# Expert page pairs of a gated attention and mixture-of-experts layer: from DMA transposes to plain 2 KB loads turned on TensorE

## The chip, the cores and the metric

The kernel runs on one core of one Trainium2 chip. A core has TensorE (PE in the profile, its weight loads are PEld), VectorE (DVE), ScalarE (ACT), GpSimd (POOL) and SyncE (SP), which here only issues transfers, and 16 DMA engines. The metric is the device time of one execution in microseconds, lower is better.

## The reference

x is [8, 512, 256]. Each row is normalised, an attention over channels runs on each of the 8 batches, and a gate made of a mixture of experts multiplies it:

```python
xn = _layernorm(x, axis=-1)
s = attention(xn, Wq, Wk, Wv, Wo)            # scores are [256, 256] per batch, over channels
scores = softmax(xn @ gate_weight.T)         # 32 experts in 8 groups; 3 groups, then 6 experts are chosen
def body(acc, ws):
    ew1, ew2, ew3, ce = ws                   # [128,256], [256,128], [128,256], weight of each row
    h = silu(x @ ew1.T) * (x @ ew3.T)
    return (acc + ce[:, None] * (h @ ew2.T), None)
shared = silu(x @ sw1.T) * (x @ sw3.T) @ sw2.T
return x + s * silu(y + shared)
```

## The kernel before

**First phase, batch by batch.** For each of the 8 batches the kernel computes the attention, the shared expert and the router. VectorE's `place` gives each of a batch's 24 x 128 (row, chosen expert) entries a slot number in a DRAM buffer `slots_d`; 128 slots are a page, and each page belongs to one expert. GpSimd scatters the normalised rows there with indirect DMAs (L436, 24 a batch, the same list `slot_at` serves the later gather). A row in a slot is 1 KB: 256 fp16 high parts and 256 fp16 low parts of the scaled values, for products of fp32 accuracy in three fp16 matmuls.

**Second phase, pair by pair.** There are 224 pages, so 112 page pairs (`PAIRS`). `in_steps` writes out each engine's order by hand: in step s each stage handles pair s plus its lead. A pair goes through these stages:

- `load_slots` (L360, SP): one DMA transpose per pair brings the 256 rows to SBUF with channels on partitions; 6 pairs deep (`DEEP`). It waits until PE's `hidden` has used the buffer six pairs ago.
- `hidden` (L760, PE): 12 fp16 matmuls of 256 columns, for both pages.
- `silu` (L594, ACT), then `hidden_rows` (L1062, DVE): the gated hidden rows, fp32.
- `turn_hidden` (L770, PE): two fp32 transposes; `turned_hidden` (L609, ACT) makes the fp16 high part, `low_hidden` (L1067, DVE) the low part.
- `expert_out` (L780, PE): 6 matmuls of 256 columns; `evict` (L616, ACT); `store_y` (L364, SP) writes the result over the pair's slots.

**The combining, behind it.** 192 gathers (L454, POOL), two per step, fetch for 128 rows at a time the result of one of their six experts, and wait for the stores of the pages they may read. `sums` (L1043, DVE) adds them with weights onto the shared expert's rows, 26 steps behind (`BEHIND`); every third step a tile of 128 rows ends with `gate` (L603, ACT) and `finish` (L1051, L1056, DVE) and SP loads the shared rows (L372), loads x (L379) and stores the output (L385).

A semaphore wait stands ahead of each stage, and every engine's queue is in order: what waits blocks all that stands behind it.

Of the kernel before, what the change touches and what calls it, by code (L numbers as in the profile page):

```python
# [86 lines left out]
def gated_attention_moe(nc, x, wq, wk_, wvT, wo, gwT, wexp, sw13T, sw2T, out):  # L87
    with ExitStack() as ctx:
        def sb(name, shape, dt=F32):
            return ctx.enter_context(nc.sbuf_tensor(name, shape, dt))  # L90
# [9 lines left out]
        slots16_d = slots_d.bitcast(F16)  # L100
# [33 lines left out]
        ident = sb("ident", [P, P])  # L134
        tri = sb("tri", [P, P], BF16)
# [14 lines left out]
        xT = part(0, RING * H).bitcast(F16).rearrange("p (k c n) -> p k c n", k=DEEP, c=2 * HC)  # L150
# [3 lines left out]
        hT_e = [part(at + 2 * P * k, 2 * P).bitcast(F16).rearrange("p (s h n) -> p s h n", s=2, h=2) for k in range(2)]  # L154
        at += 4 * P
        assert at <= work.shape[1]

# [23 lines left out]
        slot_at = sb("slot_at", [P, GATHERS], I32)  # L181
        wk = sb("wk", [P, GATHERS])
# [18 lines left out]
        acc = sb("acc", [P, 2, H])  # L201
# [7 lines left out]
        s_const = sem("s_const")  # L209
        s_w = sem("s_w")  # L210
# [52 lines left out]
        s_eab_ps, s_ehT_ps, s_ey_ps = (sem(n) for n in ("s_eab_ps", "s_ehT_ps", "s_ey_ps"))  # L263
        s_esilu, s_eh = (sem(n) for n in ("s_esilu", "s_eh"))
# [19 lines left out]
        def raw_weights(b):  # L284
            return w_all[:, (b + 1) * (EB * WEXP):(b + 2) * (EB * WEXP)].rearrange("p (e c) -> p e c", e=EB)

# [15 lines left out]
        def _(sp):  # L302
# [50 lines left out]
            def rows_of_pair(p):  # L353
                return slots_d[p * (2 * P):(p + 1) * (2 * P), :].rearrange("(h p) c -> p h c", p=P)

            def load_slots(p):
                k = p % DEEP
                if p >= DEEP:
                    sp.wait_ge(s_eab_ps, p - DEEP + 1)
                sp.dma_start_transpose(xT[:, k], slots16_d[p * (2 * P):(p + 1) * (2 * P), :]).then_inc(s_slot[k], 16)  # L360

            def store_y(p):
                sp.wait_ge(s_ey, p + 1)
                sp.dma_start(rows_of_pair(p), y_e[:, p % DEEP, :].rearrange("p (h c) -> p h c", h=2)).then_inc(  # L364
                    s_store[p % DEEP], 16)
# [21 lines left out]
            in_steps((store_y, -2, PAIRS), (load_slots, DEEP, PAIRS), (load_shared, -BEHIND + DEEP, GATHER_PAIRS),  # L387
# [6 lines left out]
        def _(pool):  # L394
# [65 lines left out]
        def _(act):  # L460
# [144 lines left out]
            def turned_hidden(p):  # L605
                if p >= 2:
                    act.wait_ge(s_ey_ps, p - 1)
                act.wait_ge(s_ehT_ps, p + 1)
                act.activation(hT_e[p % 2][:, 0].rearrange("p h n -> p (h n)"), ps[:, 4 + p % 2, 0:2 * P],  # L609
                               ACT.Copy).then_inc(s_ehThi, 1)  # L610

            def evict(p):
                if p >= DEEP:
# [3 lines left out]
            in_steps((silu, 1, PAIRS), (gate, -BEHIND, GATHER_PAIRS), (turned_hidden, 0, PAIRS),  # L617
                     (evict, -1, PAIRS))
# [3 lines left out]
        def _(pe):  # L622
# [114 lines left out]

            pe.wait_ge(s_tables, 16)
# [12 lines left out]

            def hidden(p):
                pe.wait_ge(s_slot[p % DEEP], p // DEEP * 16 + 16)
                if p >= 2:
                    pe.wait_ge(s_eh, p - 1)
                for h in range(2):
                    at = weights_at(2 * p + h)
                    for k in range(HC):
                        for n, (x_low, w_low) in enumerate(SHARED):
                            mm = pe.matmul(ps[:, 2 + p % 2, h * 2 * I:(h + 1) * 2 * I], xT[:, p % DEEP, x_low * HC + k, h * P:(h + 1) * P],  # L760
                                           w16[:, bass.ds(at + (w_low * WEXP + k * 2 * I), 2 * I)],
                                           start=(n == 0 and k == 0), stop=(n == 2 and k == HC - 1))
                mm.then_inc(s_eab_ps, 1)

            def turn_hidden(p):
                pe.wait_ge(s_eh, p + 1)
                if p >= 2:
                    pe.wait_ge(s_ehT, p - 1)
                for h in range(2):
                    mm = pe.transpose(ps[:, 4 + p % 2, h * P:(h + 1) * P], h_e[p % 2][:, h, :], ident[:])  # L770
                mm.then_inc(s_ehT_ps, 1)

            def expert_out(p):
# [3 lines left out]
                for h in range(2):  # L777
                    at = weights_at(2 * p + h)
                    for n, (h_low, w_low) in enumerate(SHARED):
                        mm = pe.matmul(ps[:, 6 + p % 2, h * H:(h + 1) * H], hT_e[p % 2][:, h_low, h, :],  # L780
# [3 lines left out]
            in_steps((turn_hidden, 0, PAIRS), (expert_out, -1, PAIRS), (hidden, 2, PAIRS))  # L784
# [3 lines left out]
        def _(dve):  # L788
# [78 lines left out]
            def place(b):  # L867
# [46 lines left out]
                dve.tensor_scalar(slot_at[:, b * BATCH_ROWS:(b + 1) * BATCH_ROWS].rearrange("p (t k) -> p t k", k=TOP_K),  # L914
                                  top8[:, :, 0:TOP_K], -1.0, None, ALU.add).then_inc(s_slots, 1)
# [103 lines left out]
            dve.tensor_copy(tile_row[:], tile_i[:])  # L1019
            dve.memset(first[:], 0.0)  # L1020
# [44 lines left out]
            def low_hidden(p):  # L1065
                dve.wait_ge(s_ehThi, p + 1)
                dve.tensor_tensor(hT_e[p % 2][:, 1].rearrange("p h n -> p (h n)"), ps[:, 4 + p % 2, 0:2 * P],  # L1067
                                  hT_e[p % 2][:, 0].rearrange("p h n -> p (h n)"), ALU.subtract).then_inc(s_ehT, 1)
            in_steps((sums, -BEHIND, GATHER_PAIRS), (hidden_rows, 1, PAIRS), (low_hidden, 0, PAIRS))
# [34 lines left out]
```

## Time and profile before

| | |
|---|---|
| device time, 3 runs | 656.84 us median (655.83 to 658.23) |
| the profiled execution, own time | 657.49 us |
| its span | 655.7 us |
| mean granted TensorE clock | 0.928 of full |
| busy: PE, DVE, ACT, POOL | 518.9, 433.9, 311.0, 380.2 us |
| DMA | 174.69 MB, mean 266 GB/s |

The span is the time from the first to the last instruction; the device time has 1.8 us more around it. Busy time is a sum over both phases, which have different limits: the first phase ends near 296 us, the second fills the rest.

### The profile page before, as it was taken

The page shows a single profiled execution, that of the slowest core. Times are in us where ns is not written, and L with a number is a line of the kernel's source. Part 1 is how long each engine was busy: PE and PEld are TensorE (multiplying, and loading weights), DVE is VectorE, ACT ScalarE, POOL GpSimd, SP SyncE. Part 2 cuts the span into 40 slices and gives each one's busy share as a digit, 9 for nine tenths or more (in the row PEclk, how much of TensorE's full clock was granted, in tenths as well). Part 3 has the DMA queues.
Part 4 walks back from the last instruction along what each step waited for, and adds up shares of the span by engine and source line. Part 5 has one row for each costly group of instructions (what it writes and reads, how often), then busy time and mean ns, then how long its engine had stood idle before and what let it go on. Part 6 is the DMA issues. An engine that isn't in the chain of part 4 may idle for free.

```text
span 655.7 us, 12537 instructions
## 1 busy us (share of the span) xinstructions
PE 518.9 (79%) x3308; PEld 384.3 (59%) x3308; DVE 433.9 (66%) x1380; ACT 311.0 (47%) x626; POOL 380.2 (58%) x401
## 2 busy tenths in 40 slices
PE   7779888888888898606999987887878787887750
PEld 7467766575766675405877655565555564555440
DVE  6997989888888969811333565665665564665584
ACT  5546565655656465412555544444444334444340
POOL 1077767676767677770005576566656565665674
PEclk8969899888888899976999999999988989999995
DMA  9999995939493442669999999999999999999993
GB/s 318 418 392 403 326 389 163 387 133 389 152 349 129 173 173 105 232 97 162 236 230 219 271 307 297 278 314 282 310 263 274 272 294 265 314 290 290 278 364 121
DMA packets 216514, 174.69 MB, mean 266 GB/s; under 512 B 128770, under 2 KB 201218, under 8 KB 215554
## 3 DMA queue, kind: packets, MB, share of 16 engines
q1 hardware_dynamic: 192514, 108.30, 64.3%
q0 software_dynamic: 18432, 50.36, 23.1%
q10 hardware_dynamic: 5504, 15.24, 6.4%
q8 instruction: 34, 0.56, 0.3%
q14 instruction: 30, 0.25, 0.1%
HBM read 52.20 MB, written 92.27 MB: 220 GB/s over the span
## 4 chain that ended last, share of the span: by engine, by line
PE 27%; DVE 26%; DMA 24%; SPq 10%; issue 5%; POOL 5%; ACT 1%; DVEq 0%; POOLq 0%; ACTq 0%
DMA out<-early 12%; PE ps L760 9%; DMA work<-slots_d 8%; SPq L360 6%; PE ps L675 4%; POOL slots_d L436 4%; PE ps L667 4%; DVE w_all L966 4%; PE ps L659 3%; DMA early<-ysh_d 3%; PE ps L780 3%; SPq L379 2%; SPq L364 2%; DVE acc L1043 2%; DVE stats L800 1%
## 5 line engine op out<-in xcount | busy, mean ns | idle before, releaser
L454 POOL DMA_INDIRECT early<-slots_d,slot_at x192 | 187.1, 974 | 166.1 <-PE ps L770 59.0
L760 PE MATMUL ps<-w_all,work 128*128 x1344 | 178.2, 280 | 62.1 <-DMA work<-slots_d 59.5
L760 PEld LDWEIGHTS ps<-w_all,work 128*128 128x128 f16 x1344 | 115.9, 100 | 118.7 <-issue 94.9
L436 POOL DMA_INDIRECT slots_d<-early,slot_at x96 | 95.8, 998 | 63.8 <-DVE slot_at L914 29.9
L594 ACT ACTIVATE work<-ps 128x256 f32<-128x256 f32 x112 | 42.9, 383 | 155.8 <-PE ps L760 151.9
L436 POOL DMA_INDIRECT slots_d<-work,slot_at x96 | 95.2, 991 | 36.8 <-issue 28.0
L780 PE MATMUL ps<-w_all,work 128*128 x672 | 94.6, 278 | 1.2 <-DVE work L1067 1.2
L1062 DVE SCALAR_TENSOR_TENSOR work<-ps,work 128x256 f32<-128x256 f32 x112 | 47.0, 420 | 64.8 <-ACT work L594 64.8
L1043 DVE SCALAR_TENSOR_TENSOR acc<-early,wk,acc 128x256 f32<-128x256 f32 x160 | 77.1, 482 | 7.6 <-DMA early<-slots_d,slot_at 4.3
L616 ACT ACTIVATE early<-ps 128x512 f32<-128x512 f32 x112 | 66.6, 595 | 23.0 <-PE ps L780 21.4
L780 PEld LDWEIGHTS ps<-w_all,work 128*128 128x128 f16 x672 | 62.2, 99 | 18.4 <-issue 10.5
L1043 DVE SCALAR_TENSOR_TENSOR acc<-early,wk 128x256 f32<-128x256 f32 x32 | 15.5, 484 | 66.7 <-DMA early<-ysh_d 66.4
L1067 DVE TENSOR_TENSOR work<-ps,work 128x256 f16<-128x256 f32 x112 | 46.8, 418 | 12.4 <-ACT work L609 12.4
L659 PE MATMUL ps<-early,work 128*128 128x256 f32 x128 | 38.7, 456 | 18.6 <-ACT work L479 18.6
L770 PE MATMUL ps<-ident,work 128*128 128x128 f32 x224 | 45.9, 288 | 5.2 <-DVE work L1062 4.9
L675 PE MATMUL ps<-work,early 128*128 128x256 f32 x128 | 36.4, 449 | 12.7 <-ACT work L561 12.7
L667 PE MATMUL ps<-xnT,sw 128*128 128x512 f16 x192 | 44.1, 379 | 1.0 <-issue 1.0
L659 PEld LDWEIGHTS ps<-early,work 128*128 128x128 f32 x128 | 28.3, 228 | 27.3 <-ACT work L479 22.1
L609 ACT ACTIVATE work<-ps 128x256 f16<-128x256 f32 x112 | 42.1, 376 | 1.8 <-PE ps L770 1.3
L675 PEld LDWEIGHTS ps<-work,early 128*128 128x128 f32 x128 | 28.4, 227 | 18.8 <-ACT work L561 14.0
L675 PE MATMUL ps<-early,work 128*128 128x256 f32 x128 | 33.5, 409 | 2.4 <-DVE work L960 2.4
L770 PEld LDWEIGHTS ps<-ident,work 128*128 128x128 f32 x224 | 26.8, 145 | 13.7 <-DVE work L1062 11.0
(148 smaller groups left out, 694.9 us busy)
## 6 DMA issues: line engine op xcount, KB each, us to landing
slots_d<-early SPq DMA_DIRECT2D x112, 256.0 KB
slots_d<-pad SPq DMA_DIRECT2D x7, 3072.0 KB, 17.0
w_all<-in_wexp ACTq DMA_DIRECT2D x7, 1536.0 KB
slots_d<-work SPq DMA_DIRECT2D x1, 5120.0 KB, 19.0
s_all<-in_x SPq DMA_DIRECT2D x8, 512.0 KB, 6.0
ysh_d<-work ACTq DMA_DIRECT2D x8, 512.0 KB, 6.2
early<-ysh_d SPq DMA_DIRECT2D x32, 128.0 KB
early<-in_x SPq DMA_DIRECT2D x32, 128.0 KB
```

What stands on the lines that cost most here:

```text
L436: pool.indirect_dma_start(slots_d[:, :], bass.IndirectOffsetOnAxis(ap=slot_at[:, at:at + 1], axis=0), split[b % XN_RING][:, t, :], None).t ...
L454: pool.indirect_dma_start(gath[:, at % GATH_RING, :], None, slots_d[:, :], bass.IndirectOffsetOnAxis(ap=slot_at[:, rank_of(at):rank_of(at) ...
L616: act.activation(y_e[:, p % DEEP, :], ps[:, 6 + p % 2, :], ACT.Copy).then_inc(s_ey, 1)
L659: mm = pe.matmul(ps[:, bank, m * H:(m + 1) * H], lhs[:, k, m * P:(m + 1) * P], rhs[:, k, :], start=(k == 0), stop=(k == HC - 1))
L667: mm = pe.matmul(ps[:, 4 + 2 * m + w, :], sw13[:, w_low, w, k, m * P:(m + 1) * P], xnT16[:, x_low, k, :], start=(n == 0 and k == 0), stop= ...
L675: mm = pe.matmul(ps[:, bank + n, t * H:(t + 1) * H], lhs[:, k, at:at + P], rhs[:, k, :], start=(k == 0), stop=(k == HC - 1))
L760: mm = pe.matmul(ps[:, 2 + p % 2, h * 2 * I:(h + 1) * 2 * I], xT[:, p % DEEP, x_low * HC + k, h * P:(h + 1) * P], w16[:, bass.ds(at + (w_l ...
L770: mm = pe.transpose(ps[:, 4 + p % 2, h * P:(h + 1) * P], h_e[p % 2][:, h, :], ident[:])
L780: mm = pe.matmul(ps[:, 6 + p % 2, h * H:(h + 1) * H], hT_e[p % 2][:, h_low, h, :], w16[:, bass.ds(at + (w_low * WEXP + HC * 2 * I), H)], s ...
L1043: dve.scalar_tensor_tensor(acc[:, k, :], gath[:, at % GATH_RING, :], wk[:, rank_of(at):rank_of(at) + 1], ysh_l[k] if at % TOP_K == 0 else ...
L1062: dve.scalar_tensor_tensor(h_e[p % 2], up(p)[:, :, 1, :], 1.0 / (X_UP * W_UP), silu_e[p % 2], ALU.mult, ALU.mult).then_inc(s_eh, 1)
L1067: dve.tensor_tensor(hT_e[p % 2][:, 1].rearrange("p h n -> p (h n)"), ps[:, 4 + p % 2, 0:2 * P], hT_e[p % 2][:, 0].rearrange("p h n -> p (h ...
```

## The change

It touches the second phase, and one step of the first.

- **Loads.** `load_slots` is a plain DMA: partition p receives slots 2p and 2p+1 of the pair, 2 KB in one piece. `store_y` writes in the same form. SP issues the load ahead of the store in each step and waits for PE's new stage instead of `hidden`.
- **Slot numbers.** So that each page still holds one expert's rows, `place` rewrites each slot number (in-page place doubled, plus the page's parity): five more small VectorE instructions per batch.
- **Turning.** `turn_rows` (PE) transposes the pair in eight fp16 transposes of 128 x 128 into one PSUM bank; `copy_turned` (ACT) copies the 128 x 1024 fp16 values to one of three SBUF buffers, which `hidden` reads.
- **Hidden halves.** `turned_hidden` leaves ScalarE; VectorE's `split_hidden` makes both halves (a cast, then the subtraction), in three buffers.
- **Leads.** `SOON` = 3 and `LATE` = 2: `turn_rows` runs 5 steps ahead, `hidden` 3 (was 2), `expert_out` 2 behind (was 1). Gathers wait for one pair more. VectorE's `sums` stand last in a step, no longer first. The last pair has one page, since at most 223 pages are in use.

```diff
             def load_slots(p):
                 k = p % DEEP
                 if p >= DEEP:
-                    sp.wait_ge(s_eab_ps, p - DEEP + 1)
-                sp.dma_start_transpose(xT[:, k], slots16_d[p * (2 * P):(p + 1) * (2 * P), :]).then_inc(s_slot[k], 16)
+                    sp.wait_ge(s_eT_ps, p - DEEP + 1)
+                sp.dma_start(slot[:, 2 * k:2 * k + 2, :].rearrange("p h c -> p (h c)"), rows_of_pair(p)).then_inc(s_slot[k], 16)
...
-            in_steps((store_y, -2, PAIRS), (load_slots, DEEP, PAIRS), (load_shared, -BEHIND + DEEP, GATHER_PAIRS),
+            in_steps((load_slots, DEEP + 2, PAIRS), (store_y, -1 - LATE, PAIRS), (load_shared, -BEHIND + DEEP, GATHER_PAIRS),
...
-                ahead = at // 2 + 20
+                ahead = at // 2 + 18 + SOON
                 if at % 2 == 0:
-                    pool.wait_ge(s_eab_ps, min(ahead + 1, PAIRS))
+                    pool.wait_ge(s_eab_ps, min(ahead + 2, PAIRS))
...
+            def copy_turned(p):
+                if p >= 3:
+                    act.wait_ge(s_eab_ps, p - 2)
+                act.wait_ge(s_eT_ps, p + 1)
+                act.activation(x_halves[p % 3], turned_pair(p), ACT.Copy).then_inc(s_eT, 1)
...
-            in_steps((silu, 1, PAIRS), (gate, -BEHIND, GATHER_PAIRS), (turned_hidden, 0, PAIRS),
-                     (evict, -1, PAIRS))
+            in_steps((evict, -LATE, PAIRS), (copy_turned, SOON + 2, PAIRS), (silu, SOON, PAIRS), (gate, -BEHIND, GATHER_PAIRS))
...
+            def turn_rows(p):
+                if p >= 2:
+                    pe.wait_ge(s_eT, p - 1)
+                pe.wait_ge(s_slot[p % DEEP], p // DEEP * 16 + 16)
+                for low in range(2):
+                    for c in range(HC):
+                        for h in range(pages_in(p)):
+                            at = ((low * HC + c) * 2 + h) * P
+                            mm = pe.transpose(turned_pair(p)[:, at:at + P], slot16[:, 2 * (p % DEEP) + h, low, c * P:(c + 1) * P],
+                                              ident16[:])
+                mm.then_inc(s_eT_ps, 1)
...
-            in_steps((turn_hidden, 0, PAIRS), (expert_out, -1, PAIRS), (hidden, 2, PAIRS))
+            in_steps((turn_hidden, 0, PAIRS), (expert_out, -LATE, PAIRS), (turn_rows, SOON + 2, PAIRS), (hidden, SOON, PAIRS))
...
+                dve.tensor_scalar(in_page[:], in_order[:], P - 1, 1, ALU.bitwise_and, ALU.logical_shift_left)
+                then(dve.tensor_scalar(page_odd[:], in_order[:], 7, 1, ALU.logical_shift_right, ALU.bitwise_and))
+                dve.tensor_tensor(in_page[:], in_page[:], page_odd[:], ALU.bitwise_or)
+                then(dve.tensor_scalar(in_order[:], in_order[:], -2 * P, None, ALU.bitwise_and))
...
+            def split_hidden(p):
+                if p >= 3:
+                    dve.wait_ge(s_ey_ps, p - 2)
+                dve.wait_ge(s_ehT_ps, p + 1)
+                dve.tensor_copy(hT_e[p % 3][:, 0].rearrange("p h n -> p (h n)"), ps[:, 4 + p % 2, 0:2 * P]).then_inc(s_ehThi, 1)
+                dve.wait_ge(s_ehThi, p + 1)
...
-            in_steps((sums, -BEHIND, GATHER_PAIRS), (hidden_rows, 1, PAIRS), (low_hidden, 0, PAIRS))
+            in_steps((split_hidden, 0, PAIRS), (hidden_rows, SOON - 1, PAIRS), (sums, -BEHIND, GATHER_PAIRS))
```

PE's order in the middle of the second phase, before: the last four of the six output matmuls (L780; the two transposes of L770 stand ahead of them), then the next pair's `hidden` (L760). REGISTER_ALU rows compute the expert's weight address, each ISA row sets it for the matmuls behind it.

```order
1524 L780 ISA
1525 L780 MATMUL ps<-w_all,work 128x256 x2
1526 L780 ISA
1527 L780 MATMUL ps<-w_all,work 128x256
1528 L760 REGISTER_ALU [waits s_eh,s_slot4]
1529 L760 REGISTER_ALU
1530 L760 ISA
1531 L760 MATMUL ps<-w_all,work 128x256 x2
```

The same place after (L805 is `expert_out`, L773 `turn_rows`, L785 `hidden`):

```order
1510 L805 ISA
1511 L805 MATMUL ps<-w_all,work 128x256 x2
1512 L805 ISA
1513 L805 MATMUL ps<-w_all,work 128x256
1514 L773 MATMUL ps<-ident,work 128x128 [waits s_slot3,s_eT]
1515 L773 MATMUL ps<-ident,work 128x128 x7
1516 L785 REGISTER_ALU [waits s_eh,s_eT]
1517 L785 REGISTER_ALU
1518 L785 ISA
1519 L785 MATMUL ps<-w_all,xnT 128x256 x2
```

Eight transposes of 128 columns now stand between the output matmuls and `hidden`, and the wait for a transfer (s_slot) has moved from `hidden` to them.

SP's queue over three steps, before:

```order
247 L364 DMA slots_d<-early 128x2x256 [waits s_ey]
248 L360 DMA_TRANSPOSE work<-slots_d 128x4x256 [waits s_eab_ps]
249 L364 DMA slots_d<-early 128x2x256 [waits s_ey]
250 L360 DMA_TRANSPOSE work<-slots_d 128x4x256 [waits s_eab_ps]
251 L372 DMA early<-ysh_d 128x256 [waits s_acc]
252 L364 DMA slots_d<-early 128x2x256 [waits s_ey]
253 L360 DMA_TRANSPOSE work<-slots_d 128x4x256 [waits s_eab_ps]
254 L379 DMA early<-in_x 128x256 [waits s_o]
255 L385 DMA out<-early 128x256 [waits s_o]
```

and after (L375 the load, L379 the store, L386 the shared rows, L393 x, L399 the output):

```order
244 L375 DMA work<-slots_d 128x512 [waits s_eT_ps]
245 L379 DMA slots_d<-early 128x512 [waits s_ey]
246 L375 DMA work<-slots_d 128x512 [waits s_eT_ps]
247 L379 DMA slots_d<-early 128x512 [waits s_ey]
248 L386 DMA early<-ysh_d 128x256 [waits s_acc]
249 L375 DMA work<-slots_d 128x512 [waits s_eT_ps]
250 L379 DMA slots_d<-early 128x512 [waits s_ey]
251 L393 DMA early<-in_x 128x256 [waits s_o]
252 L399 DMA out<-early 128x256 [waits s_o]
```

The number of issues is the same; the transposes are gone, and the load stands ahead of the store.

## Rows read from the trace of the kernel before

**Rows 1.** Windows: busy us per engine (x instructions), PEclk, DMA share, GB/s

```profile
16.00:33.00 17.00, 12.56 (x64) 8.14 (x62) 15.73 (x70) 8.96 (x15) 0.22 (x1) 0.99 1.03 418
...
320.00:350.00 30.00, 30.00 (x265) 23.67 (x264) 9.83 (x26) 16.32 (x39) 0.96 (x1) 1.00 1.09 227
...
430.00:480.00 50.00, 40.80 (x316) 26.77 (x315) 29.20 (x74) 21.72 (x53) 31.05 (x32) 1.00 1.17 292
```

**Rows 2.** Chain that ended last: start us, us, what (PE's `hidden`)

```profile
321.56 1.33 PE ps L760 x12
...
358.14 1.38 PE ps L760 x12
```

**Rows 3.** Waits in 380 to 600 us: waiter <- releaser, total us, times, longest

```profile
DVE acc L1043 <- DMA early<-ysh_d: 54.1, 23, 4.6
POOL early L454 <- DMA slots_d<-early: 46.9, 43, 2.7
PE ps L760 <- DMA work<-slots_d: 32.3, 32, 2.3
```

**Rows 4.** Timeline of SP's queue, three steps: start us, us, what

```profile
409.52 0.43 SPq L364 DMA_DIRECT2D slots_d<-early  x1
409.99 1.42 SPq L360 DMA_TRANSPOSE work<-slots_d  x1
...
412.09 2.58 SPq L360 DMA_TRANSPOSE work<-slots_d  x1
...
415.82 1.26 SPq L360 DMA_TRANSPOSE work<-slots_d  x1
...
418.23 0.43 SPq L364 DMA_DIRECT2D slots_d<-early  x1
```

**Rows 5.** Timeline of PE, first phase: start us, us, what

```profile
96.24 1.04 PE L634 MATMUL ps<-ident,early 128*128 128x128 f32 x8
97.11 1.89 PE L659 MATMUL ps<-work,early 128*128 128x256 f32 x8
...
113.89 0.22 PE L653 MATMUL ps<-sel,ones 128*128 128x128 bf16 x1
113.94 0.22 PE L654 MATMUL ps<-sel,tri 128*128 128x128 bf16 x1
```

**Rows 6.** Groups of instructions: busy us, mean ns, idle before

```profile
L1043 DVE SCALAR_TENSOR_TENSOR acc<-early,wk,acc 128x256 f32<-128x256 f32 x160 | 77.1, 482 | 7.6 <-DMA early<-slots_d,slot_at 4.3
L1062 DVE SCALAR_TENSOR_TENSOR work<-ps,work 128x256 f32<-128x256 f32 x112 | 47.0, 420 | 64.8 <-ACT work L594 64.8
L914 DVE TENSOR_SCALAR slot_at<-top 128x24 int32<-128x24 f32 x8 | 1.4, 178 | 0.3
L616 ACT ACTIVATE early<-ps 128x512 f32<-128x512 f32 x112 | 66.6, 595 | 23.0 <-PE ps L780 21.4 <-issue 1.5
L594 ACT ACTIVATE work<-ps 128x256 f32<-128x256 f32 x112 | 42.9, 383 | 155.8 <-PE ps L760 151.9 <-DVE work L1062 3.9
L485 ACT ACTIVATE work<-early 128x1024 f16<-128x1024 f32 x4 | 4.2, 1049 | 0.0
```

**Rows 7.** Waits in 30 to 295 us, as in rows 3

```profile
POOL slots_d L436 <- DVE slot_at L914: 29.9, 1, 29.9
DVE work L960 <- ACT work L530: 9.0, 5, 2.2
```

**Rows 8.** Timeline and chain: second phase's first load and matmuls, last `hidden`, last gathers

```profile
295.99 3.73 DMA work<-slots_d
...
300.31 5.30 PE L760 MATMUL ps<-w_all,work 128*128 x24 [20.26 <-DMA work<-slots_d]
...
627.88 1.47 PE L760 MATMUL ps<-w_all,work 128*128 x12
629.86 1.06 POOL L454 DMA_INDIRECT early<-slots_d,slot_at  x1 [0.30 <-DVE acc L1043]
...
646.73 0.94 POOL L454 DMA_INDIRECT early<-slots_d,slot_at  x1 [0.30 <-issue]
```

More of the change, by code:

```diff
@@ L65 @@
 BEHIND = 4 * DEEP + 2
+SOON, LATE = 3, 2
+LAST_PAGES = 1
 SLOTS = SLOT_TILES * P
@@ L68, with pages_in @@
 WARM = 28
+def pages_in(p):
+    return LAST_PAGES if p == PAIRS - 1 else 2
 def registers(nc, engine, table, at, n, most):
@@ L149, in gated_attention_moe @@
         mx, nmx, rsum, rinv = (sb(n, [P, HC]) for n in ("mx", "nmx", "rsum", "rinv"))
-        xT = part(0, RING * H).bitcast(F16).rearrange("p (k c n) -> p k c n", k=DEEP, c=2 * HC)
+        slot = part(0, RING * H, RING)
+        slot16 = part(0, RING * H).bitcast(F16).rearrange("p (k s c) -> p k s c", k=RING, s=2)
         at = RING * H
@@ L153, in gated_attention_moe @@
         at += 8 * I
-        hT_e = [part(at + 2 * P * k, 2 * P).bitcast(F16).rearrange("p (s h n) -> p s h n", s=2, h=2) for k in range(2)]
-        at += 4 * P
+        hT_e = [part(at + 2 * P * k, 2 * P).bitcast(F16).rearrange("p (s h n) -> p s h n", s=2, h=2) for k in range(3)]
+        at += 6 * P
         assert at <= work.shape[1]
+        x_halves = [xnT16[:, k].rearrange("p c n -> p (c n)") for k in range(2)] + [
+            sw13[:, 0].rearrange("p w c n -> p (w c n)")]
+        xT = [v.rearrange("p (c n) -> p c n", c=2 * HC) for v in x_halves]
         gath = early[:, 0:GATH_RING * H].rearrange("p (k c) -> p k c", k=GATH_RING)
@@ L181, in gated_attention_moe @@
         slot_at = sb("slot_at", [P, GATHERS], I32)
+        in_order, in_page, page_odd = (sb(n, [P, BATCH_ROWS], I32) for n in ("in_order", "in_page", "page_odd"))
         wk = sb("wk", [P, GATHERS])
@@ L262, in gated_attention_moe @@
         s_slot = sems("s_slot", DEEP)
-        s_eab_ps, s_ehT_ps, s_ey_ps = (sem(n) for n in ("s_eab_ps", "s_ehT_ps", "s_ey_ps"))
-        s_esilu, s_eh = (sem(n) for n in ("s_esilu", "s_eh"))
+        s_eT_ps, s_eab_ps, s_ehT_ps, s_ey_ps = (sem(n) for n in ("s_eT_ps", "s_eab_ps", "s_ehT_ps", "s_ey_ps"))
+        s_eT, s_esilu, s_eh = (sem(n) for n in ("s_eT", "s_esilu", "s_eh"))
         s_ehThi, s_ehT, s_ey = (sem(n) for n in ("s_ehThi", "s_ehT", "s_ey"))
@@ L750, in weights_at @@
                 return ((word >> (16 * (n // 3) + FIELD * (n % 3))) & (E - 1)) * (2 * WEXP)
+            def turn_rows(p):
[9 more added lines that the diff above has]
+                mm.then_inc(s_eT_ps, 1)
             def hidden(p):
-                pe.wait_ge(s_slot[p % DEEP], p // DEEP * 16 + 16)
+                pe.wait_ge(s_eT, p + 1)
                 if p >= 2:
                     pe.wait_ge(s_eh, p - 1)
-                for h in range(2):
+                for h in range(pages_in(p)):
                     at = weights_at(2 * p + h)
@@ L759, in hidden @@
                         for n, (x_low, w_low) in enumerate(SHARED):
-                            mm = pe.matmul(ps[:, 2 + p % 2, h * 2 * I:(h + 1) * 2 * I], xT[:, p % DEEP, x_low * HC + k, h * P:(h + 1) * P],
+                            mm = pe.matmul(ps[:, 2 + p % 2, h * 2 * I:(h + 1) * 2 * I], xT[p % 3][:, x_low * HC + k, h * P:(h + 1) * P],
                                            w16[:, bass.ds(at + (w_low * WEXP + k * 2 * I), 2 * I)],
@@ L768, in turn_hidden @@
                     pe.wait_ge(s_ehT, p - 1)
-                for h in range(2):
+                for h in range(pages_in(p)):
                     mm = pe.transpose(ps[:, 4 + p % 2, h * P:(h + 1) * P], h_e[p % 2][:, h, :], ident[:])
@@ L776, in expert_out @@
                     pe.wait_ge(s_ey, p - 1)
-                for h in range(2):
+                for h in range(pages_in(p)):
                     at = weights_at(2 * p + h)
                     for n, (h_low, w_low) in enumerate(SHARED):
-                        mm = pe.matmul(ps[:, 6 + p % 2, h * H:(h + 1) * H], hT_e[p % 2][:, h_low, h, :],
+                        mm = pe.matmul(ps[:, 6 + p % 2, h * H:(h + 1) * H], hT_e[p % 3][:, h_low, h, :],
                                        w16[:, bass.ds(at + (w_low * WEXP + HC * 2 * I), H)],
```

31 lines of the change are left out of this document (15 added, 16 removed).

## The prediction

> **What bounds the kernel now.** I read the windows first. From 320 to 350 us, before any gather, TensorE is busy all the time; from 430 to 480 us it is busy 40.8 of 50 us, the core moves 292 GB/s and the DMA share is at its ceiling [rows 1]. The chain of waits gives the pace of the first stretch: seventeen `hidden` starts from 321.56 to 358.14 us, so 2.29 us a pair [rows 2]. Over the whole phase 112 `hidden` fill 300.31 to 629.35 us [rows 8], 2.94 a pair. A pair moves 256 KB in, 256 KB out, 256 KB of gathers and 128 KB of shared rows, x and output, 0.918 MB; at 292 GB/s that is 3.14 us a pair once gathers run.
>
> The waits say what makes up that pace: TensorE waits for loads (32.3 us in 220), VectorE for the shared rows (54.1 us), GpSimd for stores (46.9 us) [rows 3]. All three come through SP. In its queue three pairs take 8.71 us (409.52 to 418.23), and the three transpose issues alone 5.26 of them [rows 4]. So the second phase is bound by transfers and by SP's issuing, not by an engine that computes.
>
> **First phase.** Five more small VectorE instructions per batch at 0.18 us or less, some with a chained wait: 0.8 to 1.0 us a batch [rows 6]. In the first batch GpSimd waits 29.9 us for the slot numbers and nothing hides them: +1.0. Later VectorE has 9.0 us of waits for ScalarE in five places, up to 2.2 each [rows 7], and that covers them; without the cover it would be 7 more. I take +1.0 us.
>
> **The new bound, TensorE.** Its pace now is 2.29 us a pair with nothing late. Eight fp16 transposes of 128 columns come on top. No row shows them. Below: the one pair of 16-bit matmuls of this size starts 0.05 us apart. Above: eight fp32 transposes take 0.87 us, 0.109 each [rows 5]. So 0.40 to 0.87 us a pair. The 16-bit rows are nearest in type; but one gap between two instructions that were already queued says little of eight weight loads in a row, so I take 0.066 each, 0.53 together: **2.82 us a pair**, between 2.69 and 3.16. Address rows are not added, and `pages_in` saves half a pair once, 0.6 us.
>
> The TensorE page of the Trainium skill (TensorE: Matmul & The Clock Gate, section Back-to-back issue gap) gives about 81 ns for each load and matmul of 128 columns in a sustained stream; by that figure eight cost 0.65 us and the pair 2.94.
>
> **The other engines in a step of 2.82 us.** ScalarE: eviction 0.595, silu 0.383, the copy of 1024 columns as L485's, 1.05, every third step a gate that I price like silu, 0.13 a step [rows 6]: 2.16 us. It loses the 256-column copy. Its copy is needed by `hidden` two steps later. VectorE: cast and subtraction at 0.42 each like L1062, product 0.42, two sums 0.96, a third of `finish` (two instructions like L1062) 0.28 [rows 6]: 2.50 us, and `hidden_rows` is used one step later. POOL: two gathers at 1.25 to 1.3 us (fourteen from 629.86 to 646.73) [rows 8]: 2.5 to 2.6. All below 2.82, VectorE and POOL by little. If these covers went, the pace would be theirs.
>
> **Transfers.** SP without the 5.26 us of transpose issues, with three plain ones at 0.43 instead, needs (8.71 - 5.26 + 1.29)/3 = 1.6 us a pair [rows 4]. It stops being late, and with it the shared rows. The load is issued when `turn_rows` six pairs earlier is done, some three and a half steps ahead, 9.9 us. Is the DMA fast enough? The pads of the first phase go at 418 GB/s with a share of 1.03, while transposed loads and stores alone reach 227 GB/s with 1.09 [rows 1]. A pair's 0.918 MB so takes between 2.2 us (418) and the 3.14 of now (292). The pads are plain transfers as the new loads are, so I take the lower end as nearer, and the transfers as hidden under 2.82. What is late next is nothing on TensorE; GpSimd may still wait for a store, but gathers are issued some six steps ahead of their sums.
>
> **Start and tail.** Before, the first load is issued at 295.99 and `hidden` starts at 300.31 [rows 8]. After: +1.0 for the first phase, about 3.0 for a plain load (3.73 for the transposed one), 8 transposes at half clock about 1.1, the copy and its hand-over 1.2: first `hidden` at 302.3, and 2.0 for the first pairs at half clock. Behind the last `hidden` (ends 629.35) stand 14 gathers (17.4 us to the start of the last) and 9.0 us more to the span's end, 26.4 in all [rows 8]. Before, GpSimd was behind its gate there, which would have left 10. The new gate (a gather of pair q waits for `hidden` q + 22 instead of q + 20) leaves 14 by itself, so I keep 26.4; if GpSimd is also behind, each gather more costs 1.25.
>
> **The sum.** 302.3 + 2.0 + 111 x 2.82 (313.0) + 1.3 for the last `hidden` - 0.6 + 26.4 = 644.4 of span, plus 1.8 around it: **646 us**, against 657.49 of the same execution, 11 less. The median shown (656.84) is 0.65 below that execution, so I let the forecast stand at 646. In short: time = 333.2 + 111 times the pace. The early pairs lose (20 x 0.53 = 11 us), the 91 later ones gain (3.14 to 2.82, 29 us); the rest is start and slack. It breaks even at 2.92 us a pair, which is 0.079 us for each transpose.
>
> **Rivals.**
> - *Transposes near the lower bound*, 0.05 to 0.06: pace 2.69, then 333.2 + 298.6 = 632 us. For it: the start-to-start gap in [rows 5]. Against: VectorE and POOL then are at the same pace. Chance 0.14.
> - *Loads and matmuls of the transposes overlap only in part*: the middle of the two bounds, 0.079, pace 2.92, 657 us: no change within 0.3%. The page's 81 ns above is this case (2.94, 660). For it: a weight load of 128 columns per short matmul, which none of the present second phase has. Chance 0.08.
> - *Transposes at the fp32 price* (ends slower): 0.109 each, pace 3.16, 684 us. It decides from 0.079 on. For it: the only row of eight transposes in a run; against: those are fp32. Chance 0.10.
> - *The change doesn't free the DMA* (slower): the bytes are the same, and if 292 GB/s is what this mix of reads, writes and 1 KB gathers gives, the pace behind the first 20 pairs stays 3.14: 333.2 + 20 x 2.82 + 91 x 3.14 = 675 us. For it: the share is full before. Against: 418 GB/s at a full share with plain writes. Chance 0.08. The Trainium skill (Advanced Engine Details and Errata, section X-Bar Transpose) says that transpose DMAs are as fast as regular ones, which speaks for this case; the 227 GB/s at a full share speak against it.
> - *VectorE becomes the bound* (slower): 2.50 busy, and `sums`, which hold up the next step's split, still wait for gathers, shared rows and output. Waits of 0.42 us a step bring 2.92; now it waits 54.1 us in about 71 pairs for the shared rows alone, 0.76 a pair. With 0.55 left: 3.05, 672 us. Chance 0.08.
>
> **How the numbers follow.** The forecast (pace 2.72 to 2.89, 635 to 654 us) has 0.52. About 0.3% is what a measurement here can tell from no change, 2 us. Faster: 0.52 + 0.14, and 0.01 of the others: 0.67. Same: 0.07. Slower: 0.10 + 0.08 + 0.08: 0.26. Range 630 to 676: it takes in the lower bound's case, the equal one and the middles of those at 672 and 675; it leaves out the fp32 price (0.10), the upper halves of these two (0.08) and what lies below 2.67. The likeliest case alone has 635 to 654.
>
> **What would show it.** In the changed profile: SP's load issues near 0.43 us; TensorE's waits for loads gone and `hidden` starts 2.8 us apart, with and without gathers alike; the run of eight transposes 0.5 us long; VectorE's idle time in front of the first sum of a tile gone; ScalarE's copy near 1.05 us; the DMA share in windows with gathers below the 1.17 of now. Wrong would be the forecast if `hidden` starts lie over 2.9 apart, by transposes over 0.08 each, by `turn_rows` waiting for slots, or by `hidden` waiting for s_eh, which is VectorE's.

## The result, and the profile after

The changed kernel takes **625.81 us** (623.91 to 626.74 in 10 runs) against 658.05 us (655.83 to 666.57, 10 runs) for the kernel before: ratio 0.949, 95% interval 0.946 to 0.953. It is faster by 32 us. The forecast was 646, with a range from 630 to 676. The direction was right, the size about a third of what came, and the time lies outside the range. The profiled execution took 624.92 us, its span 623.2.

The windows of the changed kernel, in the columns of [rows 1]:

```profile
16.00:33.00 17.00, 10.27 (x53) 6.24 (x50) 15.70 (x72) 8.09 (x13) 0.10 (x1) 0.92 1.03 418
320.00:350.00 30.00, 30.00 (x324) 27.69 (x322) 13.78 (x36) 21.48 (x35) 0.00 (x0) 1.00 0.64 202
430.00:480.00 50.00, 50.00 (x535) 46.11 (x533) 43.70 (x110) 37.85 (x64) 37.56 (x38) 1.00 1.01 354
```

TensorE is now busy for the whole of both stretches, with gathers (430 to 480 us) and without. Before, it was busy for 40.8 of 50 us from 430 to 480 us. Its granted clock stays at 1.00, the upper of its two levels. The core moves 354 GB/s where it moved 292.

The chain of work that ended last, in the stretch without gathers: start us, us, what. It answers to [rows 2].

```profile
318.16 0.45 PE ps L773 x8
318.61 1.31 PE ps L785 x12
319.92 0.22 PE ps L795 x2
320.14 0.66 PE ps L805 x6
320.79 0.45 PE ps L773 x8
321.24 1.31 PE ps L785 x12
```

The whole pair stands here (L785 is `hidden`): `turn_rows` 0.45, `hidden` 1.31, `turn_hidden` 0.22, `expert_out` 0.66. From one `hidden` to the next it is 2.63 us. Each of the eight transposes takes 0.0556 us. A matmul of 256 columns takes 0.109. With gathers nothing changes, as PE's timeline shows (start us, us, what; an end is modelled and overlaps the next row):

```profile
449.50 0.61 PE L773 MATMUL ps<-ident,work 128*128 128x128 f16 x8
449.94 1.47 PE L785 MATMUL ps<-w_all,sw 128*128 x12
...
452.57 1.47 PE L785 MATMUL ps<-w_all,xnT 128*128 x12
```

The waits in 380 to 600 us, which answer to [rows 3]:

```profile
POOL early L468 <- DMA slots_d<-early: 3.4, 7, 0.9
...
PE ps L805 <- ACT early L629: 1.1, 1, 1.1
```

TensorE waits for no load. VectorE's wait for the shared rows (54.1 us) has no row any more, and GpSimd's for stores fell from 46.9 to 3.4 us.

SP's queue, three steps from store to store, in the columns of [rows 4]:

```profile
410.93 0.32 SPq L379 DMA_DIRECT2D slots_d<-early  x1
411.29 0.44 SPq L375 DMA_DIRECT2D work<-slots_d  x1
...
413.93 0.43 SPq L386 DMA_DIRECT2D early<-ysh_d  x1
...
416.55 0.66 SPq L393 DMA_DIRECT2D early<-in_x  x1
417.26 0.51 SPq L399 DMA_DIRECT2D out<-early  x1
417.82 0.46 SPq L375 DMA_DIRECT2D work<-slots_d  x1
418.82 0.32 SPq L379 DMA_DIRECT2D slots_d<-early  x1
```

The nine issues of the three steps (three loads, three stores, and one each of the shared rows, x and the output) take 3.9 us in 7.89, which is 1.3 us a pair. A load is issued in 0.45 us. What SP waits for now is ScalarE's eviction (101.3 of the 220 us from 380 to 600 us, ahead of its stores), so it is ahead of its work and not behind it.

The groups that answer to [rows 6]: busy us, mean ns, idle before.

```profile
L1075 DVE SCALAR_TENSOR_TENSOR sw<-early,wk,sw 128x256 f32<-128x256 f32 x160 | 78.0, 487 | 6.0 <-DMA early<-slots_d,slot_at 2.6
L1101 DVE CAST work<-ps 128x256 f16<-128x256 f32 x112 | 47.4, 423 | 57.8 <-PE ps L795 57.6
L608 ACT ACTIVATE xnT<-ps 128x1024 f16<-128x1024 f16 x75 | 76.3, 1019 | 19.3 <-PE ps L773 19.0
```

The idle time of VectorE now stands in front of the cast, and TensorE ends it. VectorE waits for TensorE, not the reverse.

The start, from the chain: start us, us, what. It answers to [rows 8].

```profile
294.27 2.37 DMA slots_d<-work,slot_at
296.77 2.81 DMA work<-slots_d
299.57 2.11 issue
301.68 1.02 PE ps L773 x8
302.73 1.03 ACT xnT L608
303.81 1.03 PE ps L773 x8
304.84 2.35 PE ps L785 x12
```

### The profile page after: what moved, and what is told of

It is laid out like the page before. It is cut to its first block, busy times and chain, and to the rows that moved or that the text cites. A ratio compares the mean times of both kernels' runs of the same rounds, so it can differ in the third digit from the quotient of the medians.

```text
span 623.2 us, 14664 instructions
## 1 busy us (share of the span) xinstructions
PE 530.6 (85%) x4190; PEld 452.4 (73%) x4190; DVE 487.4 (78%) x1533; ACT 382.1 (61%) x626; POOL 380.3 (61%) x401
## 4 chain that ended last, share of the span: by engine, by line
PE 59%; DVE 27%; POOL 5%; issue 5%; DMA 2%; ACT 2%; POOLq 0%; DVEq 0%; ACTq 0%; SPq 0%
PE ps L785 23%; PE ps L805 11%; PE ps L773 8%; PE ps L687 4%; POOL slots_d L450 4%; PE ps L679 4%; DVE w_all L997 4%; PE ps L795 4%; PE ps L671 4%; DVE stats L825 2%; DVE xnT L878 1%; DVE sw L1075 1%; DVE top L861 1%; POOL early L468 1%; DVE early L951 1%
## 5 line engine op out<-in xcount | busy, mean ns | idle before, releaser
L785 PE MATMUL ps<-w_all,xnT 128*128 x894 | 111.0, 274 | 0.0
L805 PE MATMUL ps<-w_all,work 128*128 x669 | 91.4, 273 | 1.7 <-ACT early L629 1.1
L1101 DVE CAST work<-ps 128x256 f16<-128x256 f32 x112 | 47.4, 423 | 57.8 <-PE ps L795 57.6
L785 PEld LDWEIGHTS ps<-w_all,xnT 128*128 128x128 f16 x894 | 84.9, 98 | 9.0
L608 ACT ACTIVATE xnT<-ps 128x1024 f16<-128x1024 f16 x75 | 76.3, 1019 | 19.3 <-PE ps L773 19.0
L773 PE MATMUL ps<-ident,work 128*128 128x128 f16 x892 | 69.3, 222 | 18.6 <-issue 18.3
L1075 DVE SCALAR_TENSOR_TENSOR sw<-early,wk,sw 128x256 f32<-128x256 f32 x160 | 78.0, 487 | 6.0 <-DMA early<-slots_d,slot_at 2.6
L773 PEld LDWEIGHTS ps<-ident,work 128*128 128x128 f16 x892 | 60.0, 99 | 21.7 <-issue 18.7
L805 PEld LDWEIGHTS ps<-w_all,work 128*128 128x128 f16 x669 | 65.2, 98 | 8.6 <-issue 2.3
L785 PE MATMUL ps<-w_all,sw 128*128 x444 | 54.5, 273 | 0.0
L785 PEld LDWEIGHTS ps<-w_all,sw 128*128 128x128 f16 x444 | 41.9, 98 | 4.2
```

Of the source, the lines that this page charges most:

```text
L608: act.activation(x_halves[p % 3], turned_pair(p), ACT.Copy).then_inc(s_eT, 1)
L773: mm = pe.transpose(turned_pair(p)[:, at:at + P], slot16[:, 2 * (p % DEEP) + h, low, c * P:(c + 1) * P], ident16[:])
L1075: dve.scalar_tensor_tensor(acc[:, k, :], gath[:, at % GATH_RING, :], wk[:, rank_of(at):rank_of(at) + 1], ysh_l[k] if at % TOP_K == 0 else ...
```

## The experiments

Every kernel was timed beside the kernel before, and the ratios are to that kernel. The first two groups ask what made the pace of 2.63 where 2.82 was forecast, the third whether the DMA rate is a limit; the others take the smaller parts of the change apart and try something better. Windows stand in the columns of [rows 1], chains as start us, us, what.

### How long is a transpose?

`e1_turn_twice` makes each transpose twice, `e2_turn_one` leaves seven of eight away from the third pair on:

```diff
-                for low in range(2):
+                for low in (0, 1, 0, 1):                  # e1_turn_twice
...
+                            if p >= 2 and (low, c, h) != (1, HC - 1, pages_in(p) - 1):
+                                continue                   # e2_turn_one
```

> The changed kernel with the eight fp16 transposes of each pair done twice, into the same places. Theory A, the pace of the second phase is TensorE's array time and a transpose costs 0.055 us: the pace goes from 2.63 to 3.07 us a pair and the time by 111 x 0.44 = 49 us, to 675 us. Theory B, TensorE has slack behind the transfers (the DMA share is 1.00): less, 20 to 45 us more. Theory C, the transposes hide in gaps of TensorE's instruction issue and cost more once the gaps are full (0.08): 697 us.

> The changed kernel with one of the eight transposes of each pair from the third on; the rest is left out, so the products use stale values, and the copies keep their size. Theory A, the array sets the pace everywhere: about 2.25 us a pair before the gathers begin, and then the next bound: GpSimd at two gathers of 1.25 us (2.5) if the transfers can go above 350 GB/s; 626 - 20 x 0.38 - 91 x 0.13 = 607 us. Theory B, 350 GB/s at a share of 1.00 is the limit of the transfers: 2.6 us a pair behind the first 20, 617 us. If the issue of instructions were what adds 0.1 us to TensorE's pace in the kernel before, the stretch ahead of the gathers shows 2.3 instead of 2.25 and short waits for issue ahead of weight loads.

`e1_turn_twice`: 672.08 us (671.4 to 672.82), ratio 1.016 (1.009 to 1.022). Its chain in the same columns as above:

```profile
336.38 0.89 PE ps L773 x16
337.28 1.31 PE ps L785 x12
...
340.36 1.31 PE ps L785 x12
```

Sixteen transposes take 0.89 us and the pair 3.08, so the second eight cost as much as the first, 0.0556 each. `hidden` still takes 1.31. Doubling this one cost makes the kernel 1.6% slower than the one before: between 2.63 us and the break-even of 2.92 there is room for 0.29 us a pair, and 0.45 is more.

`e2_turn_one`: 612.67 us, ratio 0.927 (0.921 to 0.933). Without seven transposes the pace should fall by 0.39 to 2.24. It fell to 2.39 only, and the chain shows where the rest is:

```profile
337.52 0.06 PE ps L775
337.58 1.51 PE ps L787 x12
```

The twelve matmuls of `hidden` (L787 here) take 1.51 us instead of 1.31. From 380 to 600 us this kernel also has a row of waits that the changed kernel lacks:

```profile
PEld ps L787 <- issue: 24.5, 103, 1.0
```

With few transposes ahead of them, the matmuls wait for TensorE's own queue. What stands between them there are the register and address instructions; the next experiment takes these out. With gathers `e2_turn_one` moves 374 GB/s from 380 to 480 us, so the 350 GB/s of the changed kernel is no ceiling of the transfers.

### What was in the 2.29 us of before?

Both kernels with the weights of a fixed expert for each page, so that no address comes from a register and no such instruction stands between the matmuls:

```diff
-                return ((word >> (16 * (n // 3) + FIELD * (n % 3))) & (E - 1)) * (2 * WEXP)
+                return (tile % E) * (2 * WEXP)
```

> The kernel before with fixed expert weights: every address is a constant, so the register and address instructions between the matmuls of the second phase are gone, and the weights used are the wrong ones. Theory A, TensorE's 2.29 us a pair in the stretch without gathers was 2.18 of array time and 0.11 of waiting for instructions: that stretch shows 2.18, and the whole time is 0 to 2 us less, since transfers and SP's issues set the rest. Theory B, the 0.11 is something else (semaphores, transfers): 2.29 stays.

> The changed kernel with the same fixed weights. Theory A, the eight transposes have no address instructions and give the instruction issue the time to catch up, so the array is fed without gaps already: the pace stays 2.63 and the time within 0.3%, save for the start. Theory B, instruction issue is still part of the 2.63: the pace falls to 2.5, 612 us.

The chain of the kernel before at this place, and then that of the same kernel with fixed weights:

```profile
337.46 1.46 PE ps L760 x12
...
339.80 1.48 PE ps L760 x12
```

```profile
336.39 1.31 PE ps L760 x12
...
338.57 1.31 PE ps L760 x12
```

Twelve matmuls take 1.31 us and not 1.33 to 1.48, and the pace is 2.183 us instead of 2.29 (thirteen `hidden` starts from 318.76 to 344.96 us). So 0.11 us of the base pace was TensorE's own instruction issue. The trace of the kernel before shows the same without an experiment, just ahead of the stretch that [rows 2] begins with:

```profile
312.58 1.31 PE ps L760 x12
...
314.76 1.31 PE ps L760 x12
...
316.95 1.40 PE ps L760 x12
```

The third to the eighth pair start 2.18 us apart, with 1.31 us for the twelve matmuls; from then on it is 2.29 on average. That fits with a queue that starts filled and then runs at the pace of its instruction issue, though no run shows how full the queue was. The changed kernel with fixed weights keeps 2.63 exactly, and takes 622.76 us (622.55 to 624.04), 1 to 3 us below the change with its addresses. So in its pace nothing was left to take away: 2.183 + 8 x 0.0556 is 2.63. The reading that fits both runs is that TensorE's queue works off the address instructions of the coming matmuls while eight transposes run, which need no address.

`e3_before_fixed_weights` as a whole took 642.95 us, ratio 0.972 (0.964 to 0.980), 15 to 20 us less, where 0 to 2 less was expected: the same instructions cost time where loads are late, too. From 380 to 580 us it made 1315 matmuls where the kernel before made 1259, and its `hidden` starts lie 3.05 us apart instead of 3.21, at a DMA share of 1.16 to 1.17 as before. Why freeing 0.11 us gives 0.16 a pair there was not tried.

### Is the core's DMA rate the limit?

`e5_before_plain_loads` is the kernel before with one line changed. The rows come in untransposed, so the products are of wrongly placed values, with equal bytes and equal work:

```diff
-                sp.dma_start_transpose(xT[:, k], slots16_d[p * (2 * P):(p + 1) * (2 * P), :]).then_inc(s_slot[k], 16)
+                sp.dma_start(xT[:, k].rearrange("p c n -> p (c n)"), slots16_d[p * (2 * P):(p + 1) * (2 * P), :].rearrange("(p h) c -> p (h c)", p=P)).then_inc(s_slot[k], 16)
```

> The kernel before with the DMA transposes of the page pairs replaced by plain loads of the same bytes, 2 KB to a partition; nothing turns the rows, so the products are of unturned data. Theory A, the transposes (their transfers and SP's 1.3 to 2.6 us issues) are what held the second phase at 2.94 us a pair: TensorE's waits for loads vanish, 2.3 us a pair before the gathers and about 2.5 with them, where GpSimd's two gathers stand; near 605 us. Theory B, the bytes hold it: pace 3.0 behind the first 20 pairs, 650 us.

603.62 us (602.44 to 606.43), ratio 0.920 (0.912 to 0.927). Its windows:

```profile
320.00:350.00 30.00, 29.98 (x264) 23.53 (x263) 9.81 (x26) 16.32 (x39) 2.70 (x3) 1.00 0.77 230
...
380.00:430.00 50.00, 50.00 (x439) 39.29 (x438) 40.24 (x101) 29.02 (x74) 38.25 (x39) 1.00 1.06 388
430.00:480.00 50.00, 47.96 (x392) 33.74 (x391) 36.28 (x91) 26.58 (x66) 38.12 (x39) 1.00 1.04 365
```

The same transfers that stood at 292 to 295 GB/s from 380 to 480 us now reach 365 to 388. This one line is worth some 54 us.

It frees two things at once. One is SP's queue: in [rows 4] the nine issues of three pairs fill 8.71 us without a pause, and here nine issues take 4.0 us in 6.91 (409.32 to 416.23). The other is the DMA engines' own time. From 320 to 350 us both kernels move the same bytes at the same pace of TensorE, 227 and 230 GB/s, and the DMA share is 1.09 in [rows 1] and 0.77 here. The whole queue that carries the loads and stores (packets, MB, share of 16 engines over the span), first in the kernel before and then here:

```profile
q1 hardware_dynamic: 192514, 108.30, 64.3%
```

```profile
q1 hardware_dynamic: 90370, 108.29, 51.8%
```

For the same bytes its packets take 422 us of the 16 engines before (64.3% of 655.7) and 312 us here (51.8% of 602.4): 0.98 us more for each transposed load. No run frees SP's queue alone or the engines alone, so which of the two set the old pace stays open.

The other way round, `e6_after_dma_turned` keeps the new leads, the order and VectorE's two halves, and gives the transposing back to the DMA engines, with the old slot numbers and 1 KB rows that go with it:

```diff
-                    sp.wait_ge(s_eT_ps, p - DEEP + 1)
-                sp.dma_start(slot[:, 2 * k:2 * k + 2, :].rearrange("p h c -> p (h c)"), rows_of_pair(p)).then_inc(s_slot[k], 16)
+                    sp.wait_ge(s_eab_ps, p - DEEP + 1)
+                sp.dma_start_transpose(xT_d[:, k], slots16_d[p * (2 * P):(p + 1) * (2 * P), :]).then_inc(s_slot[k], 16)
...
-            in_steps((turn_hidden, 0, PAIRS), (expert_out, -LATE, PAIRS), (turn_rows, SOON + 2, PAIRS), (hidden, SOON, PAIRS))
+            in_steps((turn_hidden, 0, PAIRS), (expert_out, -LATE, PAIRS), (hidden, SOON, PAIRS))
```

> The changed kernel with the DMA transposes put back: old slot numbers, 1 KB rows, no turning on TensorE and no copy on ScalarE; the longer leads, the three buffers, VectorE's two halves, SP's load ahead of its store, VectorE's sums last and the one-page last pair stay. Theory A, the transposed transfers are the bound: 3.0 to 3.1 us a pair with gathers, 645 to 655 us. Theory B, much of the gain is from leads and order, which take the waits away: 630 us.

665.77 us (661.29 to 667.14), ratio 1.011 (1.003 to 1.020). Its windows:

```profile
380.00:430.00 50.00, 36.09 (x291) 26.79 (x289) 31.24 (x79) 15.78 (x35) 27.03 (x29) 0.97 1.16 263
430.00:480.00 50.00, 39.59 (x320) 29.76 (x320) 37.35 (x95) 17.29 (x37) 31.27 (x33) 0.97 1.16 288
```

The share is 1.16 again, at 263 to 288 GB/s. The leads, the order and the two halves, without the plain loads, make the kernel no faster, but 1.1% slower. So the gain is the loads' form. The Trainium skill (Advanced Engine Details and Errata, section X-Bar Transpose) says that on TRN2 transpose DMAs are as fast as regular ones. The runs here disagree: each transposed load takes 0.98 us more of the engines' time than a plain one of the same bytes.

### Which smaller parts matter?

`e7_after_1kb` gives back the old slot numbers, with two pieces of 1 KB per partition. `e8_after_short_leads` gives back the leads. `e9_after_act_high` lets ScalarE make the high hidden half again:

```diff
-                return slots_d[p * (2 * P):(p + 1) * (2 * P), :].rearrange("(p h) c -> p (h c)", p=P)
+                return slots_d[p * (2 * P):(p + 1) * (2 * P), :].rearrange("(h p) c -> p h c", p=P)   # e7_after_1kb
...
-SOON, LATE = 3, 2
+SOON, LATE = 2, 1                                        # e8_after_short_leads
...
+            def turned_hidden(p):                        # e9_after_act_high
+                if p >= 3:
+                    act.wait_ge(s_ey_ps, p - 2)
+                act.wait_ge(s_ehT_ps, p + 1)
+                act.activation(hT_e[p % 3][:, 0].rearrange("p h n -> p (h n)"), ps[:, 4 + p % 2, 0:2 * P],
+                               ACT.Copy).then_inc(s_ehThi, 1)
```

> The changed kernel with the old slot numbers and with loads and stores of two 1 KB rows per partition instead of one of 2 KB; all else stays. Theory A, what counts is that the transfers are plain, not the length of their pieces: pace 2.63, time within 0.5% of 626, and some 1 us less at the start, since five VectorE instructions a batch are gone. Theory B, 1 KB pieces cost the 16 DMA engines more: the share rises above 1.05 and loads come late, 635 to 650 us.

> The changed kernel with SOON = 2 and LATE = 1, so that turn_rows runs 4 steps ahead, hidden 2, and expert_out 1 behind, as before. Theory A, TensorE is fed by the queue order alone and each result has a step to arrive: 2.63 stays, time 0 to 3 us less, for a shorter fill and drain. Theory B, with one step less ScalarE's copy or VectorE's halves arrive late, and TensorE waits 0.1 to 0.4 us a pair: 637 to 670 us.

> The changed kernel, but the high half of the turned hidden rows is made by ScalarE again (one fp16 copy of 256 columns from PSUM per pair, as before the change); VectorE only subtracts. Theory A: TensorE alone sets the pace after the change, and ScalarE (2.16 us a pair by its own rows, plus about 0.38 for this copy = 2.54) still fits under 2.63: pace 2.63 us a pair, whole time within 0.3 per cent of the changed kernel (about 624 to 627 us). Then moving this copy to VectorE was not needed. Theory B: ScalarE, with a copy of 1.02 us standing in its queue, hands the high half over late, TensorE waits for it at the output matmuls: pace 2.7 to 2.8, 635 to 645 us.

> The changed kernel itself, unchanged, on the same chip as the others of this group. Both theories: 624 to 628 us, pace 2.63 us a pair.

| kernel | us, median (lowest to highest) | ratio to before, 95% | pace, us |
|---|---|---|---|
| the change | 625.81 (623.91 to 626.74) | 0.949 (0.946 to 0.953) | 2.63 |
| e10_after_again, on the chip of e9 to e12 | 623.39 (622.79 to 626.08) | 0.949 (0.943 to 0.954) | 2.63 |
| e7_after_1kb | 621.70 (620.81 to 625.40) | 0.949 (0.941 to 0.957) | 2.63 |
| e8_after_short_leads | 624.53 (623.86 to 624.58) | 0.951 (0.944 to 0.958) | 2.63 |
| e9_after_act_high | 624.62 (620.67 to 625.09) | 0.948 (0.940 to 0.956) | 2.63 |

None of the three can be told from the change. Pieces of 2 KB give nothing over 1 KB: the core moves 349 GB/s in `e7_after_1kb` from 430 to 480 us, TensorE is never late. Nor were the longer leads needed, nor the move of the copy to VectorE. The window of `e9_after_act_high`:

```profile
430.00:480.00 50.00, 50.00 (x535) 46.13 (x533) 36.27 (x90) 42.57 (x82) 38.42 (x39) 1.00 1.01 348
```

ScalarE is busy for 42.6 of 50 us and VectorE for 36.3, and TensorE goes on at 535 matmuls. Both divisions of this work leave the two engines under 2.63 us a pair, and the time is the same.

### A better version

While no gathers run, transposed loads are hidden, as [rows 2] shows. `e11_hybrid` loads the first 20 pairs with DMA transposes and turns the others on TensorE. Like `e7_after_1kb` it has the old slot numbers and 1 KB pieces, which by themselves changed nothing. `e12_hybrid_start` adds an earlier page table.

```diff
+BY_DMA = 20
...
+                if p < BY_DMA:
+                    sp.dma_start_transpose(xT_d[:, k], slots16_d[p * (2 * P):(p + 1) * (2 * P), :]).then_inc(s_slot[k], 16)
+                    return
...
+                x_of = xT_d[:, p % DEEP] if p < BY_DMA else xT[p % 3]
```

```diff
-                        14: (s_m_ps, b + 1), 18: (s_at_ps, 2 * b + 2)}
+                        18: (s_at_ps, 2 * b + 2)}       # e12_hybrid_start, and page_table() moved ahead of low_weights(b - 1)
```

> The changed kernel with the old slot numbers and 1 KB pieces, and with the first 20 pairs loaded by DMA transposes (no transposes on TensorE, no copy on ScalarE for them); all later pairs plain and turned on TensorE. Theory A: in the first 20 pairs no gathers run, the DMA engines have room for transposed loads, and TensorE's pace there falls from 2.63 to 2.29 us a pair (20 x 0.34 = 7 us), and the first hidden starts some 1.5 us earlier: about 613 us, against 621.7 for the same kernel with all pairs turned on TensorE. Theory B: the transposed loads and the stores are late again behind their slow issues, or the handing over from one kind to the other costs more than it saves: 620 us or more.

> The kernel of the run before this one, with two edits at the end of the first phase: VectorE writes the page table (each page's expert) ahead of the low halves of the last batch instead of behind them, and GpSimd's cast no longer waits in one of its places for TensorE's gate product. Theory A: the table's round trip through DRAM (about 12 us from its write to TensorE's registers) holds the start of the second phase, so the first hidden comes 3 to 5 us earlier and the time is 3 to 5 us less, about 609 us. Theory B: the last rows' scatter holds it, or the displaced low halves come late by as much: within 1 us of the run before.

`e11_hybrid`: **615.99 us** (613.53 to 618.40), ratio 0.937 (0.931 to 0.943), 7.4 us below the changed kernel on the same chip. PE's timeline shows both paces, the first two rows among the first 20 pairs, the others behind them:

```profile
322.64 1.52 PE L801 MATMUL ps<-w_all,work 128*128 x12
324.87 1.57 PE L801 MATMUL ps<-w_all,work 128*128 x12
...
349.30 1.47 PE L801 MATMUL ps<-w_all,xnT 128*128 x12
351.93 1.47 PE L801 MATMUL ps<-w_all,xnT 128*128 x12
```

The first `hidden` starts at 301.59 us against 302.68 in `e10_after_again`, the pace is 2.2 to 2.3 us to begin with and 2.63 later. No cost of the hand-over shows: the `hidden` starts around it (336.35 to 344.04 us) lie 2.34, 2.72 and 2.63 us apart.

`e12_hybrid_start`: 617.12 us (616.69 to 620.67), no gain: about what theory B says, 1.1 us above `e11_hybrid`. The table is written 4.05 us earlier (275.30 against 279.35 us in `e11_hybrid`), but GpSimd's scatter of the last rows now waits 2.75 us for TensorE, which fits with the low halves of the last batch coming later:

```profile
288.02 0.96 POOL L458 DMA_INDIRECT slots_d<-work,slot_at  x1 [0.30 <-issue]
291.73 0.96 POOL L458 DMA_INDIRECT slots_d<-work,slot_at  x1 [2.75 <-PE ps L697]
```

The last scatter starts at 298.06 us instead of 295.48, and the first `hidden` at 304.46 instead of 301.59.

## Why the prediction was wrong

**The step that failed** is "The new bound, TensorE": 2.29 + 0.53 = 2.82 us a pair. Measured: 2.63. That is 111 x 0.19 = 21 us, all of the miss. It has two parts.

- *The base.* 2.29 us was taken as TensorE's work with nothing late, "address rows are not added". Nothing was late, but 0.11 of it was TensorE's own instruction issue, which `e3_before_fixed_weights` took away. The eight transposes don't add to those 0.11 us, the pair with them is as long with the address instructions as without (`e4_after_fixed_weights`). That is 12 us of the 21. The two rows of [rows 2] held the hint: twelve matmuls of one kind took 1.33 and 1.38 us, and a few pairs earlier 1.31. Since this base stood in the rivals too, the range's floor of 630 rested on it, and so the range missed.
- *The transpose.* 0.066 was taken between 0.05 and 0.109, and it is 0.0556, the same in a run of eight and of sixteen. That is 8 x 0.0104 x 111 = 9 us. The start-to-start gap of [rows 5], 0.05, told it better than the fp32 row. The Trainium skill (TensorE: Matmul & The Clock Gate, section Back-to-back issue gap) has about 81 ns for a load and matmul of 128 columns in a stream. The trace does not agree: 55.6 ns at a granted clock of 1.00, the upper of the two levels. The same section's formula for an isolated gap, N/2.4 + 2.5 ns, gives 55.8 for 128 columns, and that is what this stream shows.

**The rest of the sum.** First `hidden` at 302.3 forecast, 304.64 measured. Two things were left out there: 2.11 us of TensorE's issue after the load had landed, and a third `turn_rows` ahead of the first `hidden` (1.03 us). In `e10_after_again` the 2.11 us are absent and the first `hidden` starts at 302.68. Its page table was read 1.8 us earlier (289.37 against 291.13 us), which fits with TensorE waiting there for the table's registers (in `e1_turn_twice` and `e2_turn_one`, too, its first work starts 10.6 us after the read of the table, as here), but that was not tried by itself. The cold start was put at +2.0 and came out at -2.0, because the first pairs have no output matmuls ahead of them: the first six intervals sum to 13.8 us, not 15.8. In the tail 16 gathers start behind the last `hidden`, not 14; two more at 1.25 us are the +2.5 (28.9 against 26.4). With the end's two small terms, -0.5 each, this comes to -0.2 in all. So the formula 333.2 + 111 x 2.63 = 625.1 gives the measured 624.92, partly by cancelling.

**What held.** SP is freed: 1.3 us a pair, 1.6 forecast, load issues at 0.45 us. The transfers are hidden: the 0.918 MB of a pair in 2.63 us are 349 GB/s, which the windows show, and that is demand, since `e5_before_plain_loads` goes to 388. The run of eight transposes is 0.45 us long (0.5 forecast). ScalarE's copy takes 1.02 us (1.05 forecast). The three engines by their groups: ScalarE 0.597 + 0.383 + 1.019 + 0.410/3 = 2.14 us (2.16), VectorE 2.52 (2.50), GpSimd 2.5 to 2.6. All lie under TensorE's pace even at 2.63. The first phase became 0.8 us longer (first load issued at 296.77 against 295.99; +1.0 forecast), but that is not clear of the spread: in kernels with the old slot numbers this load is issued between 293.76 (`e7_after_1kb`) and 298.39 us (`e3_before_fixed_weights`). The pace is the same with and without gathers, as forecast. The early pairs lose 0.34 us each, not 0.53, the later ones gain about 0.5.

**The rivals.** *Transposes near the lower bound* (0.14) was the case for the transposes, 0.0556; its 632 us was still 6 too high by the base. *Loads and matmuls overlap only in part*, and *the fp32 price*: excluded by 0.0556. *The DMA is not freed*: excluded by the windows of `e5_before_plain_loads`, which reach 388 GB/s. Two readings in this rival do not hold, though. The 227 GB/s of [rows 1] were no limit of the transposed loads but what TensorE asked for: 0.524 MB in 2.29 us are 229. And a share near or above 1 is no ceiling: TensorE waits for no load at 1.01 in the changed kernel. *VectorE becomes the bound*: its idle time stands behind TensorE, in front of the cast, and `e9_after_act_high`, which takes 0.42 us a pair off it, is no faster. The break-even that the prediction named, 2.92 us a pair, agrees with the sign of `e1_turn_twice`, slower at 3.08.

## What to carry to other kernels

Ask of a pace that "nothing is late" in it whether it is streaming or issuing: equal instructions with unequal durations in the chain say issuing, and work that needs no new address can hide it. A transposing DMA can be priced by replacing its form alone, with wrong data and equal bytes; the difference between 603.6 and 625.8 us is then about what the turning on TensorE costs. Stages where the transfers have room, as here the first 20 pairs, do better with the DMA's transposes. When a step has four engines near one pace, moving work between the others is worth nothing, as `e9_after_act_high` shows for one copy.

## What the runs showed of the hardware

- fp16 transposes of 128 x 128 run at 0.0556 us each, weight load included, in runs of 8 and 16; fp16 matmuls of 256 columns at 0.109. The granted clock stays at 1.00 over windows in which each pair has eight of these transposes beside 20 other matmuls.
- The register and address instructions of TensorE cost 0.11 us per pair of pages where 20 matmuls stand in it, and nothing where eight transposes that need none stand among them (`e3_before_fixed_weights`, `e4_after_fixed_weights`).
- The DMA share is no measure of bytes: with gathers, 263 to 308 GB/s at 1.16 to 1.17 with transposed loads, 365 to 388 at 1.04 to 1.06 with plain ones. A transposed load of 256 KB took 0.98 us more of the 16 engines' time than a plain one, and its issue on SP 1.63 us against 0.48 (medians from 380 to 580 us). A piece of 1 KB or of 2 KB made no difference to the time.
- The small page table takes 9.4 to 12.3 us from the issue of its write to that of its read (279.35 to 291.13 us in the changed kernel), for transfers of 0.1 KB. What fills that time no run took apart.
